# Layer normalisation of the tower's rows: from VectorE to ScalarE, with scale and bias per partition

### What does this kernel compute?

```python
def _layer_norm(x, g, b):
    mu = jnp.mean(x, axis=-1, keepdims=True)
    var = jnp.mean((x - mu) ** 2, axis=-1, keepdims=True)
    return (x - mu) * jax.lax.rsqrt(var + EPS_LN) * g + b
...
h = _layer_norm(h + states @ Wo + bo, ln_g, ln_b)
for l in range(mlp_w.shape[0]):
    h = h + jax.nn.silu(h @ mlp_w[l] + mlp_b[l])
return h @ Wout + bout
```

### Which lines change?

VectorE's last eight operations of step 3 are replaced by one small operation that forms `nb` = -mean x `rs` for all eight groups. ScalarE gets a step 3: it waits for that operation and writes `xn` = `rs` x y + `nb` in eight activations of 128x128, from PSUM, with scale and bias as columns. TensorE's waits on `xn` are unchanged.

```diff
-        rs, rt, rv = sb("rs", [P, NT]), sb("rt", [P, NT]), sb("rv", [P, NT])
+        rs, nb, rt, rv = sb("rs", [P, NT]), sb("nb", [P, NT]), sb("rt", [P, NT]), sb("rv", [P, NT])
...
+                elif k == 3:
+                    act.wait_ge(sem("rstd"), b + 1)
+                    if b:
+                        act.wait_ge(sem("pe_xnT"), NC * b)
+                    for c in range(NC):
+                        y = bank[tower_bank(b) + 1 + 2 * c].rearrange("p (n f) -> p n f", n=TC)
+                        for n in range(TC):
+                            af(xn[:, c, n, :], y[:, n, :], ACT.Identity, "xn", scale=rs[:, c * TC + n:c * TC + n + 1],
+                               bias=nb[:, c * TC + n:c * TC + n + 1])
...
                     rsqrt(rv[:, 0:NT], NT)
-                    if b:
-                        dve.wait_ge(sem("pe_xnT"), NC * b)
-                    for c in range(NC):
-                        for n in range(TC):
-                            v.tensor_scalar(xn[:, c, n, :], y[c][:, n, :], bns[:, c, n, 0:1],
-                                            rs[:, c * TC + n:c * TC + n + 1], ALU.subtract, ALU.mult
-                                            ).then_inc(sem("xn"), 1)
+                    v.scalar_tensor_tensor(nb[:], bns[:, :, :, 0].rearrange("p c n -> p (c n)"), -1.0, rs[:, 0:NT],
+                                           ALU.mult, ALU.mult).then_inc(sem("rstd"), 1)
```

### Where does the old version spend its time?

How to read it: one execution, slowest core, us unless ns; L and a number is a source line. 1 busy time by engine, 2 the same in 40 slices (tenths; PEclk the granted TensorE clock), 3 DMA queues, 4 the chain that set the end, 5 groups by cost and what they waited for, 6 DMA issues and landing times.

```text
span 428.4 us, 4954 instructions
## 1 busy us (share of the span) xinstructions
PE 313.1 (73%) x1741; PEld 159.8 (37%) x1741; DVE 234.9 (55%) x689; ACT 176.9 (41%) x288; POOL 78.6 (18%) x87
## 2 busy tenths in 40 slices
PE   3041737649297248496699999999888879986996
PEld 3030213524144243262133434334343442654564
DVE  3587143894771766869856856866831230253121
ACT  0001423026266004143256665575476644444452
POOL 7777777740000110000120000000000000000000
PEclk9999955669669759588579999999999987998799
DMA  5711111110019993019973000000000000000000
GB/s 137 146 28 28 25 28 26 25 18 0 1 71 207 162 224 50 1 50 245 180 200 51 0 2 2 1 2 2 0 2 1 2 0 0 2 13 2 12 13 14
DMA packets 25497, 21.08 MB, mean 49 GB/s; under 512 B 4840, under 2 KB 21564, under 8 KB 25404
## 3 DMA queue, kind: packets, MB, share of 16 engines
q1 hardware_dynamic: 23424, 18.65, 20.9%
q0 software_dynamic: 2048, 2.10, 2.7%
HBM read 12.36 MB, written 8.39 MB: 48 GB/s over the span
## 4 chain that ended last, share of the span: by engine, by line
PE 56%; DVE 21%; POOL 7%; ACT 7%; issue 6%; DMA 1%; SPq 0%; DVEq 0%; ACTq 0%
PE ps L1201 8%; POOL prob L429 7%; PE ps L1235 7%; PE ps L1177 5%; PE ps L1318 3%; PE ps L1334 3%; PE ps L1343 3%; PE ps L1004 3%; PE ps L1113 3%; PE ps L1216 2%; PE ps L1207 2%; ACT bias L451 2%; PE ps L1095 2%; PE ps L1051 2%; PE ps L1138 2%
## 5 line engine op out<-in xcount | busy, mean ns | idle before, releaser
L451 ACT ACTIVATE prob<-ps 128x512 f32<-128x512 f32 x128 | 72.5, 595 | 43.1 <-PE ps L1201 37.9
L429 POOL DMA_INDIRECT prob<-in_table,idx x64 | 64.0, 1000 | 20.1 <-issue 19.2
L886 DVE TENSOR_REDUCE mx<-ps 128x1 f32<-128x96 f32 (+6 forms) x56 | 36.6, 654 | 31.5 <-PE ps L1177 31.4
L1201 PE MATMUL ps<-qst,kst 102*128 102x512 bf16 (+9 forms) x232 | 49.9, 295 | 1.2 <-ACT prob L451 0.7
L1177 PE MATMUL ps<-kst,qst 96*128 96x512 bf16 x128 | 43.7, 430 | 7.3 <-DVE mx L892 7.3
L888 DVE TENSOR_REDUCE mx<-ps 128x1 f32<-128x864 f32 (+6 forms) x56 | 36.3, 648 | 1.1 <-PE ps L1177 1.1
L1235 PE MATMUL ps<-prob,vt 128*32 128x512 f32 x256 | 35.6, 631 | 0.0
L451 ACT ACTIVATE bias<-ps,fbi,fsc 128x512 f32<-128x512 f32 x24 | 18.5, 777 | 22.5 <-PE ps L1318 21.1
L451 ACT ACT_TABLE_LOAD x9 | 11.5, 1283 | 37.7 <-DVE sc L727 37.6
L440 POOL COPY bias<-pend 64x1024 f32<-64x1024 f32 x4 | 4.2, 1038 | 122.7 <-DMA skewed<-bias 95.6
L1201 PEld LDWEIGHTS ps<-qst,kst 102*128 102x128 bf16 (+2 forms) x232 | 17.5, 99 | 18.3 <-ACT prob L451 10.3
(11 more groups left out here) (217 smaller groups left out, 508.8 us busy)
## 6 DMA issues: line engine op xcount, KB each, us to landing
skewed<-bias SPq DMA_DIRECT2D x4, 1536.0 KB, 11.6
bias<-skewed SPq DMA_DIRECT2D x8, 512.0 KB, 7.8
query_key_parts<-part SPq DMA_DIRECT2D x6, 256.0 KB, 2.0
qst<-query_key_parts SPq DMA_DIRECT2D x12, 128.0 KB, 5.7
kst<-query_key_parts SPq DMA_DIRECT2D x12, 128.0 KB, 6.2
prob<-in_table,idx POOLq DMA_INDIRECT x64, 2.4
w<-in_w SPq DMA_DIRECT2D x1, 576.0 KB, 13.8
bias<-in_x SPq DMA_DIRECT2D x1, 544.0 KB
```

Source lines behind the costliest of these rows:

```text
L429: pool.indirect_dma_start(emb[:, n, k, :], None, a["table"], bass.IndirectOffsetOnAxis(ap=idx[:, k, n:n + 1].bitcast(U32), axis=0)).then_i ...
L451: nc.scalar.activation(out, in_, func, **kw).then_inc(sem(done), 1)
L886: v.tensor_reduce(mx[:, b, n, h, 0:1], s1024[:, 0:lo], AX.X, ALU.max)
L1201: return mm(o[:, q0 - t0:q1 - t0], kst[0:rows_, b, h, k * P:(k + 1) * P], qst[0:rows_, b, h, q0:q1], start=start, stop=True, skip_group_ch ...
```

### How long did it take before?

| what | before |
| --- | --- |
| time, median of 3 runs | 433.74 us (432.13 to 434.86) |
| the profiled execution's own time | 429.99 us |
| its span in the profile | 428.4 us |
| TensorE (PE) busy | 313.1 us, 73% |
| VectorE (DVE) busy | 234.9 us, 55% |
| ScalarE (ACT) busy | 176.9 us, 41% |
| GpSimd (POOL) busy | 78.6 us, 18% |
| DVE, normalisation of the rows (line 797) | 16 operations 128x128, 401 ns each by the median |
| DVE, one operation of the reciprocal root on 128x8 | 0.17 us, and 0.20 us from one start to the next |

### What was expected?

The prediction took the serial hand-over VectorE, TensorE, ScalarE to set the end where the change acts; 0.2 + 2.8 - 2.65 = +0.35 us per tower, +0.7 us for both, gave 434.4 us, range 431.8 to 437.0 us.

### Did it help?

The kernel now needs 0.83% more time.

| | before | after |
| --- | --- | --- |
| median of 20 executions | 434.0 us (428.31 to 438.02) | 436.2 us (431.84 to 438.57) |
| mean of the 20 | 434.2 us | 435.6 us |
| ratio after to before, 95% interval | | 1.0083 (1.0044 to 1.0122) |
| profiled execution | 429.99 us, span 428.4 us | 436.15 us, span 434.6 us |

By the ratio the change costs 3.6 us (1.9 to 5.3). The ratio compares only executions within 1.5% of the fastest of their own kernel, and as single executions of one kernel here spread over 7 to 11 us, it leaves out 9 of the 20 of before and 1 of the 20 of after. The means of all 20 are 1.4 us apart, plus or minus 1.7.

The account below looks back on a forecast made before the run.

Parts of the forecast that it names:

- the operation is on the chain and ScalarE free for it: Normalisation in both towers: VectorE's eight operations stand in the chain of waits, 2.65 us each time, while ScalarE is idle.
- The term for the small operation: Each tower's hand-over: one small VectorE operation is put in, 0.2 us.
- The term for ScalarE: Each tower's normalisation: eight activations of 128x128 take 2.8 us, between 2.4 us (extra hidden but once) and 3.7 us (none hidden).
- The gain for the first half: ScalarE's gain step comes after all eight activations; before, it also began only as the eighth VectorE operation ended.
- The sum: Hand-over of each tower: 0.2 + 2.8 - 2.65 = +0.35 us, for both towers +0.7 us.
- freeing VectorE buys nothing: Both towers: VectorE's freed 2.65 us gains nothing, as TensorE turns later to the other sequence, or VectorE only waits.
- the extra 0.18 us never hides: Rival on ScalarE's activations: scale and bias cost in full, both towers lose 2.5 us, 436.2 us, still within 1%.

Follow-up runs that it names:

- second trace of after: The changed kernel run once more with no edit; mean 435.3 us of 12 executions, ratio 1.0101 (1.0050 to 1.0151) to the kernel before.

### Why the prediction had the hand-over right and the whole outcome wrong

The changed kernel measured slower, by 3.6 us (1.9 to 5.3) as the ratio has it and by 1.4 us (plus or minus 1.7) in the means of 20 executions. The main cause, and the only part that is shown: the normalisation stands in the serial hand-over of the tower, and ScalarE's form of it is 0.46 us longer per tower than VectorE's, 0.9 us in all (3.80 to 4.26 us from the last step of the reciprocal root to the first residual layer, in both towers, and the same within 0.01 us in every other trace in which nothing else was changed or stretched there). With the pass done four times over, 17.6 us more on ScalarE, the kernel took 17.4 us more: the delay goes through one to one.

- The claim that the operation is on the chain and ScalarE free for it was right: VectorE's 2.65 us in the chain of waits became ScalarE's 2.91 us.
- The term for the small operation, 0.2 us, was right: 0.20 us to the next start.
- The term for ScalarE, "I take 2.8 us" for eight activations, was chosen between 2.4 and 3.7 us and came out at 2.91 us: of the 0.18 us that scale and bias add to one activation, about 0.11 us hid behind the one in front. The gain for the first half had to wait in ScalarE's queue until all eight were done, as forecast, and started 2.75 us after the first of them, against 2.57 us before. The sum, +0.35 us per tower, measured +0.46 us, so +0.9 us in place of +0.7 us for both.
- The claim that freeing VectorE buys nothing was right: the other sequence's reduction, which VectorE does next in the first tower, was now ready at 93.22 us, and TensorE turned to that sequence only at 96.69 us.
- The failed step is the sum as a forecast of the whole outcome, "for both +0.7 us", and with it 434.4 us: the comparison gave 3.6 us (1.9 to 5.3) and a median of 436.2 us, which is within the forecast range of 431.8 to 437.0 us, but five times the forecast difference. The sum put the change of every stretch outside the hand-over at nothing, without a reason. They do change: two executions of the unchanged kernel differed by 3.2 us behind the towers, 2.9 us of it where TensorE, busy in both, got its full clock at about 220 or 226 us; and the changed kernel had 44.6 us between the towers in both of its traces, against 41.2 us in both of the unchanged one, 2.7 us of it as part of its matmuls there ran at 1.2 GHz. That the rival "the extra 0.18 us never hides" gave 436.2 us, the measured median, is luck: it needed 3.7 us for eight activations, and they took 2.91 us.
- How much of the remaining 2.7 us of the ratio's 3.6 us belongs to the change is not settled, and its cause stays open. The kernel before, compared with itself in the same way, gave 1.0059 (1.0002 to 1.0115), which is 2.5 us for no change at all. Over all executions, 32 of after and 83 of before (one of 691.56 us left out), the means are 435.5 and 434.8 us: 0.7 us apart, plus or minus 1.0 us, in which the hand-over's 0.9 us fits and 3.6 us does not. Against a pure accident stands that the long stretch came in both traces of after, and again (44.6 us) with the pass done four times over. Against a fixed consequence stands that with ScalarE in the first tower only, the same instructions up to that point, the stretch was 41.9 us and the mean time equal to that of before (0.0 us, plus or minus 1.5). But that run was on another chip than the second trace of after and the one with four passes, where the unchanged kernel had the short stretch; that the long one needs both the change and that chip is not tested.
- What small shifts set off besides: with 0.4 us of delay per tower on VectorE alone the kernel was 1.8 us slower (plus or minus 1.1), with one small operation more per tower on VectorE 2.9 us (plus or minus 2.0), and with ScalarE in the second tower only 3.0 us (plus or minus 1.6). What was put into their hand-overs explains 0.8, 0.4 and 0.5 us, and for the last two that lies outside the interval. Their traces have small VectorE operations of 0.17 us stretched to 0.97 or 0.99 us beside GpSimd's copy or fill, which the kernel before misses by luck of timing; the kernel with ScalarE in the first tower only has them too and was not slower, so these stretched operations alone don't explain the means. In the traces of after this struck only once, between the towers: an operation of 0.29 us took 0.92 us. That part, 0.6 us of the 3.4 us by which this stretch was longer, is in four of the seven traces other than after's two.

### What carries over to other kernels?

When an operation in a serial hand-over moves to a freer engine, what counts is the time from one start to the next on the new engine, plus whatever must be prepared for it; that the new engine is idle at that moment only keeps the work from queueing, and its idle time elsewhere counts for nothing. In a chain with idle TensorE between short bursts, a change of 1 us lies below what the granted clock and one-off collisions move in single executions (7 to 11 us here): compare the kernel before with itself first, take means over all executions beside the ratio, and read the size of the change from the hand-over in the trace, not from the difference of two spans.

### What did the runs show of the hardware that was not expected?

- Activations of 128x128 from PSUM with scale and bias as columns lasted 0.45 to 0.49 us but followed each other every 0.35 us; VectorE's operations of the same size lasted 0.40 us and followed every 0.32 us. The two engines are nearly even at this size.
- TensorE's granted clock changed between 1.2 and 2.4 GHz at other places in two executions of one kernel, at about 220 and at about 226 us, with TensorE busy throughout; that place alone moved 2.9 us. The Trainium skill, TensorE: Matmul & The Clock Gate, "What's actually happening", says that the gate follows how busy the array has lately been and that its reckoning isn't started with the kernel. That the same kernel got its clock at different places agrees with it.
- VectorE operations on 128x8 took 0.97 to 0.99 us instead of 0.17 us when GpSimd was copying or filling in SBUF. VectorE's normalisation from PSUM, beside the same copy of GpSimd, took its usual 2.64 us.
